# A Mamba-2 layer with a quantised feed-forward layer on eight cores: gate projections last in each group, convolution taps as single steps, every period's order written out, x loaded first

## The chip, the cores and the metric

The kernel runs as one program on the 8 cores of one Trainium2 chip. Cores 0 to 3 are one die, 4 to 7 the other. The time is in device microseconds (us), of the slowest core. The cores don't talk to each other: each computes its own 128 tokens, and the tokens before them as far as it needs them.

## What is computed

The reference, cut to what matters (b = 2 sequences, s = 512 tokens, 512 features, 128 heads of 64, 8 groups of 16 heads, state size 128):

```python
h = x * rsqrt(mean(x * x) + EPS) * norm_w
proj = einsum('bsd,od->bso', h, in_proj_w)             # gate 8192, hid 8192, B 1024, C 1024, dt 128
hBC = silu(causal_conv(hBC, conv_w, conv_b))           # four taps along the tokens
dt = softplus(dt + dt_bias);  A_full = -exp(A_log) * dt
Y_diag = (C B^T * L) @ (hid * dt)                      # inside a chunk of 128 tokens
Y_off = C @ prev_states * exp(A_cs)                    # from the chunks before
y = Y_diag + Y_off + Dp * hid
ygr = y * silu(gate);  ygr = ygr * rsqrt(mean(ygr * ygr, by group) + EPS)
x = layernorm(x + x + einsum('bsd,od->bso', ygr * gnorm_w, out_proj_w))
out = layernorm(x + (silu(x @ gate_proj) * (x @ up_proj)) @ down_proj)   # weights int32, scales by 128 rows
```

## The kernel before

**Tiles.** A core takes a window of four chunks of 128 tokens; the last is its own, three are the past (masked where there is none). The work goes group by group (g = 0 to 7). Every matrix product of the attention half is made of three bf16 matmuls: high times high, high times low, low times high (helper `three`, L479 to L481). So each weight is split into a high part (ScalarE, L1024) and a low part (GpSimd, L2108) before TensorE uses it.

**A group.** `item(g, i)` is one projection into a PSUM bank, in the order of the table ITEMS. Ten of twelve items are convolved (h0 to h7, B, C), two are gates (g0, g1). A convolved item of 512 tokens takes 12 matmuls of 512 columns. Then ScalarE writes bias plus tap 3 (`tap`, L1053), and VectorE adds the other three taps straight from the bank, one instruction each (`conv`, L1558), each waiting for the one before. From the second group on the items use two banks in turn (`item_bank`), so item n may start only when the third tap of item n - 2 has read its bank; a gate's bank is free after one ScalarE instruction (`silu_gate`).

**The rest of a group** is spread over this and the next two periods: `hid_tokens` (transposes), `scores`, `decay_logs`, `states`, `y_diag`, `y_from_state`, `y_channels` (transposes) and `project_out` on TensorE; `x2_weighted`, `m_scores`, `own`, `state_lo`, then `y_diag_sum`, `state_decayed`, `y_state_sum`, `gated` and `y_lo` on VectorE. `gated` (L1671) gives what `y_channels` (L658) transposes; `y_lo` (L1686) gives the low part that `project_out` takes.

**Order.** Nothing schedules this program: each engine's block is a list of calls, and semaphores alone tie the engines together. Periods 2 to 6 are one loop body (`for s in range(2, G - 1)`) on each engine; the start and the last period are written out. VectorE also has work outside the pattern: `scaled` and `ffn_lo` (feed-forward weights, made ahead), `zero_terms` (L1725 to L1730) in period 3 and `scale_parts` (L1735 to L1739) in period 4, both ahead of the taps of h4.

**Start and end.** SP's queue loads four chunks of x (256 KB each), with `w_dt` (256 KB) and `dt_bias` (64 KB) between them, then the units of weights (512 KB, two items each) and small tables. The chunks are squared (ScalarE, L1165), scaled (VectorE, L1765) and transposed (TensorE, L709). After group 7 comes a layer norm (`x1_normed`, transposed at L747), and the feed-forward layer: `scale_rows` (L740), `gate_up`, `down`.

## Time and profile before

| | |
|---|---|
| median of 3 runs | 474.73 us (474.66 to 474.81) |
| the profiled execution, its own time | 473.92 us |
| its span on the slowest core (core 4) | 471.9 us |
| spans of the eight cores | 467.0 to 471.9 us |
| PE / DVE / ACT / POOL busy | 92% / 84% / 81% / 79% |
| mean granted TensorE clock, core 4 | 0.98 of full |

The profile follows one execution, of core 4 where nothing else is said. PE is TensorE, DVE VectorE, ACT ScalarE, POOL GpSimd. A row of the timeline gives the start, the duration, and in brackets how long the engine sat idle before it and what it waited for. "x3" means three such instructions in a row. The granted clock is the share of TensorE's full clock: 1.00 is 2.4 GHz, 0.50 is 1.2 GHz. Instructions of one engine overlap a little, so that what a row lasts is a bit more than the distance to the next row.

### The profile page before, as it was taken

To read this page: it belongs to the slowest core of one execution; us is meant where nothing else is said; L and a number is where in the kernel's file an instruction comes from. 1 tells how busy PE (TensorE), PEld (TensorE's weight loads), DVE (VectorE), ACT (ScalarE), POOL (GpSimd) and SP (SyncE) were. 2 spreads that over 40 slices of the span, in tenths; PEclk is the share of its full clock that TensorE was granted. 3 is DMA by queue.
4 is the path that set the end of the run, shared out by engine and by line. 5 is a ranking of instruction groups with operands and counts; after the bars stand their busy time and mean duration, and the time that the engine had idled before them with its cause. 6 is when DMAs were issued, how large, how long until landed. Compare 5 with 4: busy or idle time off the path is not lost. (4 is left out here: it accounts for less than half of the span.)

```text
span 471.9 us, 8606 instructions; the slowest of 8 cores (467.0 to 471.9 us)
## 1 busy us (share of the span) xinstructions
PE 433.0 (92%) x2867; PEld 238.5 (51%) x2914; DVE 396.7 (84%) x642; ACT 381.1 (81%) x612; POOL 374.0 (79%) x248
## 2 busy tenths in 40 slices
PE   0999888999999898999899999999999999779995
PEld 0645444555455454555355545554655454427763
DVE  2479899799998799899989777977897799886974
ACT  3699868999986996899689998999999899443442
POOL 5779878688999599959798799779999998951430
PEclk9999999999999999999899999999999999877999
DMA  8645742466639443654445446634654443323400
GB/s 224 211 149 175 238 111 80 154 174 199 168 102 266 136 141 130 226 177 130 140 176 131 142 158 222 178 99 152 212 172 148 132 129 101 130 86 113 185 27 22
DMA packets 24379, 71.33 MB, mean 151 GB/s; under 512 B 6147, under 2 KB 6957, under 8 KB 24336
## 3 DMA queue, kind: packets, MB, share of 16 engines
q1 hardware_dynamic: 24336, 70.78, 48.3%
q8 instruction: 24, 0.39, 0.3%
q14 instruction: 19, 0.16, 0.1%
HBM read 70.09 MB, written 0.67 MB: 150 GB/s over the span
## 5 line engine op out<-in xcount | busy, mean ns | idle before, releaser
L2108 POOL TENSOR_TENSOR wr<-wst,wr 128x1024 bf16<-128x1024 f32 x104 | 224.0, 2173 | 13.4 <-ACT wr L1024 13.4
L1558 DVE SCALAR_TENSOR_TENSOR hid<-bank,cparam,hid 128x511 f32<-128x511 f32 (+2 forms) x192 | 142.6, 746 | 21.9 <-ACT hid L1053 16.9
L1024 ACT ACTIVATE wr<-wst 128x1024 bf16<-128x1024 f32 x104 | 107.8, 1054 | 5.6 <-DMA wst<-w_in 3.6
L479 PE MATMUL bank<-hT,wr 128*128 128x512 bf16 (+1 forms) x297 | 106.4, 362 | 3.7 <-DVE hid L1558 2.3
L480 PE MATMUL bank<-hT,wr 128*128 128x512 bf16 (+1 forms) x299 | 107.1, 362 | 0.4
L481 PE MATMUL bank<-hT,wr 128*128 128x512 bf16 (+1 forms) x299 | 107.1, 362 | 0.3
L2124 POOL TENSOR_TENSOR x<-x2f,x 128x512 bf16<-128x512 f32 x48 | 56.4, 1181 | 28.7 <-ACT x L1126 28.7
L1053 ACT ACTIVATE hid<-bank,cparam 128x512 f32<-128x512 f32 x64 | 49.7, 776 | 11.7 <-PE bank L481 10.8
L479 PEld LDWEIGHTS bank<-hT,wr 128*128 128x128 bf16 x304 | 29.8, 98 | 35.5 <-DVE hid L1558 5.1
L481 PEld LDWEIGHTS bank<-hT,wr 128*128 128x128 bf16 x304 | 29.8, 98 | 32.1
L480 PEld LDWEIGHTS bank<-hT,wr 128*128 128x128 bf16 x304 | 29.8, 98 | 29.2 <-issue 0.2
L2115 POOL TENSOR_TENSOR mh<-mf,mh 128x512 bf16<-128x512 f32 x32 | 39.5, 1244 | 5.6 <-ACT mh L1114 5.6
L1060 ACT ACTIVATE hid<-hid 128x512 f32<-128x512 f32 x64 | 37.7, 626 | 0.5 <-DVE hid L1558 0.4
L604 PE MATMUL bank<-ident,hid 128*128 128x128 f32 x256 | 36.2, 274 | 1.4 <-DVE x2f L1605 1.4
L604 PEld LDWEIGHTS bank<-ident,hid 128*128 128x128 f32 x256 | 29.9, 141 | 9.1 <-issue 2.7
L1605 DVE TENSOR_TENSOR x2f<-bank,w_state 128x512 f32<-128x512 f32 x48 | 32.6, 682 | 0.8 <-POOL x L2124 0.4
L1126 ACT ACTIVATE x<-x2f 128x512 bf16<-128x512 f32 x48 | 29.7, 627 | 3.4 <-DVE x2f L1605 3.4
L479 PE MATMUL bank<-wr,hT 128*128 128x512 bf16 x63 | 24.5, 390 | 4.4 <-DVE hid L1558 4.4
L481 PE MATMUL bank<-wr,hT 128*128 128x512 bf16 x63 | 24.5, 389 | 0.2
L481 PE MATMUL bank<-wr,yhl 128*128 128x512 bf16 x63 | 24.4, 387 | 0.2
L480 PE MATMUL bank<-wr,hT 128*128 128x512 bf16 x61 | 23.9, 392 | 0.1
L480 PE MATMUL bank<-wr,yhl 128*128 128x512 bf16 x61 | 23.6, 388 | 0.3
(284 smaller groups left out, 954.4 us busy)
## 6 DMA issues: line engine op xcount, KB each, us to landing
wst<-w_in SPq DMA_DIRECT2D x72, 512.0 KB, 4.7
wst<-w_out SPq DMA_DIRECT2D x32, 512.0 KB, 4.3
fst<-wgu SPq DMA_DIRECT2D x8, 512.0 KB, 5.5
wst<-wgu SPq DMA_DIRECT2D x6, 512.0 KB, 5.3
fw<-sgu SPq DMA_DIRECT2D x4, 512.0 KB, 8.2
wst<-wdn SPq DMA_DIRECT2D x4, 512.0 KB, 5.0
fst<-wdn SPq DMA_DIRECT2D x3, 512.0 KB, 4.7
hid<-x SPq DMA_DIRECT2D x4, 256.0 KB, 5.6
```

The source lines that it names most:

```text
L479: pe.matmul(out_ap, a_hi, b_hi, start=first, stop=False)
L480: pe.matmul(out_ap, a_hi, b_lo, start=False, stop=False)
L481: return pe.matmul(out_ap, a_lo, b_hi, start=False, stop=last)
L604: mm = pe.transpose(token_bank("t", t)[:, i * P:(i + 1) * P], hid[:, g % 2, half * NB // 2 + i, c * P:(c + 1) * P], ident[:, :])
L1024: act.activation(wr[:, 0, n % RS, :], wst[:, r % RW, :], ACT.Copy).then_inc(S["act_Wh"], 1)
L1053: act.activation(o, src, ACT.Identity, bias=cparam[:, g, i, 4:5], scale=cparam[:, g, i, 3:4]).then_inc(S["act_tap"], 1)
L1060: act.activation(o, o, ACT.Silu).then_inc(S["act_hs"], 1)
L1558: dve.scalar_tensor_tensor(out=o, in0=src, scalar=cparam[:, g, i, 3 - d:4 - d], in1=o, op0=ALU.mult, op1=ALU.add).then_inc(S["dve_tap"] if ...
L1605: dve.tensor_tensor(heads(x2f[:, i % 2, :]), heads(token_bank("t", t)[:, :]), half_heads(wst8[:, c, :], g, half), ALU.mult).then_inc(S["dv ...
L2108: pool.tensor_tensor(wr[:, 1, n % RS, :], wst[:, RAW_AT["unit", n] % RW, :], wr[:, 0, n % RS, :], ALU.subtract).then_inc(S["pool_Wl"], 1)
L2115: pool.tensor_tensor(mh[:, 1, qs, :].rearrange("p h i -> p (h i)"), mf[:, q % 2, :], mh[:, 0, qs, :].rearrange("p h i -> p (h i)"), ALU.su ...
L2124: pool.tensor_tensor(x2[:, 1, c, hs], x2f[:, i % 2, :], x2[:, 0, c, hs], ALU.subtract).then_inc(S["pool_X2l"], 1)
```

## The change

- ITEMS puts both gates last: h0 h1 h2 h3 B C h4 h5 h6 h7 g0 g1. The unit of h6 and h7 is loaded and split ahead of the gates' units.
- `conv(g, name, d)` is one tap, and the lists on VectorE call each by itself. In 49 of 160 places something else now stands between a tap and the next of the same item; between first and third tap of 40 items stand 76 other instructions, 31 of them taps of other items, 45 other steps.
- All eight periods are written out on all four engines, each in its own order.
- The loads: x first, then norm_w, two units, the convolution's parameters, then w_dt. At the end of SP's list some feed-forward loads change places.
- `x_normed(0)` no longer waits behind `mean_square_x(3)`; the triangles on GpSimd are made before the first split.

```diff
-ITEMS = ["h0", "h1", "h2", "h3", "B", "C", "h4", "h5", "g0", "h6", "h7", "g1"]
+ITEMS = ["h0", "h1", "h2", "h3", "B", "C", "h4", "h5", "h6", "h7", "g0", "g1"]
...
-            def conv(g, name):
+            def conv(g, name, d):
...
-                dve.wait_ge(S["act_tap"], n + 1)
-                for d in range(1, 4):
-                    if d > 1:
-                        dve.wait_ge(S["dve_tap"], 2 * n + d - 1)
...
+                if d == 1:
+                    dve.wait_ge(S["act_tap"], n + 1)
+                else:
+                    dve.wait_ge(S["dve_tap1" if d == 2 else "dve_tap2"], n + 1)
...
-            for s in range(2, G - 1):
-                p, g, o = s, s - 1, s - 2
-                item(p, 0)
-                y_from_state(o, 1)
-                item(p, 1)
...
+            item(3, 0)
+            hid_tokens(2, 0)
+            y_from_state(1, 0)
+            item(3, 1)
```

**The start of SP's queue**, the difference (hid is where x lands, wst the units of weights, nw norm_w, btmp w_dt):

```order
 L302 UNCONDITIONAL_BRANCH
-L373 DMA hid<-x 128x512
+L373 DMA hid<-x 128x512 x4
+L376 DMA nw<-norm_w 128x4
+L322 DMA wst<-w_in 128x1024 x2
+L379 DMA cparam<-convp 128x400
 L382 DMA btmp<-w_dt 128x512
-L373 DMA hid<-x 128x512
+L322 DMA wst<-w_in 128x1024
 L385 DMA dbias<-dt_bias 128x128
-L373 DMA hid<-x 128x512 x2
-L322 DMA wst<-w_in 128x1024
```

The four chunks of x now stand in one row, and w_dt and dt_bias come after the first two units.

**VectorE, the work outside the pattern.** Before, in period 3, behind the taps of C (zsc, zs_hl: `zero_terms`; hid<-bank0: taps of h4 of group 3, whose bank the gate g0 takes next):

```order
L1605 TENSOR_TENSOR x2f<-bank3,w_state 128x512
L1627 TENSOR_TENSOR sth<-bank6,sth 128x512
L1708 TENSOR_TENSOR fst<-fst,fw 128x1024
L1725 SCALAR_TENSOR_TENSOR zsc<-zq,zsc 128x168
L1728 CAST zs_hl<-zsc 128x168
L1730 TENSOR_TENSOR zs_hl<-zsc,zs_hl 128x168
L1677 TENSOR_SCALAR ms<-ms 128x1
L1558 SCALAR_TENSOR_TENSOR hid<-bank0,cparam,hid 128x511
L1558 SCALAR_TENSOR_TENSOR hid<-bank0,cparam,hid 128x510
L1558 SCALAR_TENSOR_TENSOR hid<-bank0,cparam,hid 128x509
```

Now, between periods 2 and 3, behind the taps of h7 of group 2 (ssp, ssc: `scale_parts`; yt, hh: `own` of group 1; hid<-bank0: the first taps of h0 of group 3):

```order
L2107 CAST ssp<-ssc 128x168
L2108 TENSOR_TENSOR ssc<-ssc,ssp 128x168
L2109 CAST ssp<-ssc 128x168
L2110 TENSOR_TENSOR ssc<-ssc,ssp 128x168
L2111 CAST ssp<-ssc 128x168
L1991 TENSOR_TENSOR yt<-bank3,dsk 128x512
L1992 TENSOR_TENSOR hh<-bank3,hh 128x512
L2097 SCALAR_TENSOR_TENSOR zsc<-zq,zsc 128x168
L2100 CAST zs_hl<-zsc 128x168
L2102 TENSOR_TENSOR zs_hl<-zsc,zs_hl 128x168
L1930 SCALAR_TENSOR_TENSOR hid<-bank0,cparam,hid 128x511
L1930 SCALAR_TENSOR_TENSOR hid<-bank0,cparam,hid 128x510
```

`zero_terms` and `scale_parts` left the places ahead of h4 and stand together where TensorE has the gates of group 2 and then h0 of group 3.

**VectorE, the end of group 7.** Before (bank4 and bank5: halves 0 and 1 of y; L1671: `gated`, half 0 and 1):

```order
L1637 TENSOR_TENSOR bank4<-bank4,yt 128x512
L1637 TENSOR_TENSOR bank5<-bank5,yt 128x512
L1650 TENSOR_TENSOR ytmp<-bank6,ea 128x512
L1650 TENSOR_TENSOR ytmp<-bank7,ea 128x512
L1661 TENSOR_TENSOR bank4<-bank4,ytmp 128x512
L1661 TENSOR_TENSOR bank5<-bank5,ytmp 128x512
L1671 TENSOR_TENSOR yt<-bank4,gate 128x512
L1671 TENSOR_TENSOR yt<-bank5,gate 128x512
L1713 TENSOR_TENSOR wst<-wst,bank0 128x512
L1713 TENSOR_TENSOR wst<-wst,bank1 128x512
L1686 SCALAR_TENSOR_TENSOR yhl<-bank3,gn,yhl 128x128 x4
L1686 SCALAR_TENSOR_TENSOR yhl<-bank2,gn,yhl 128x128 x4
```

Now (L2043: `gated`; L1999: the low part of the second half's state):

```order
L2022 TENSOR_TENSOR ytmp<-bank6,ea 128x512
L2009 TENSOR_TENSOR bank4<-bank4,yt 128x512
L2033 TENSOR_TENSOR bank4<-bank4,ytmp 128x512
L2043 TENSOR_TENSOR yt<-bank4,gate 128x512
L1999 TENSOR_TENSOR sth<-bank7,sth 128x512
L2009 TENSOR_TENSOR bank5<-bank5,yt 128x512
L2022 TENSOR_TENSOR ytmp<-bank7,ea 128x512
L2033 TENSOR_TENSOR bank5<-bank5,ytmp 128x512
L2043 TENSOR_TENSOR yt<-bank5,gate 128x512
L2058 SCALAR_TENSOR_TENSOR yhl<-bank3,gn,yhl 128x128 x4
```

Half 0 is gated before half 1 is summed, no longer seventh of eight; and the scaled feed-forward weights (L1713 before) come after the first `y_lo`.

## Rows read from the trace of the kernel before

**Rows 1.** The page's part 1: engine, busy us, share of the span, instructions.

```profile
...
PE 433.0 (92%) x2867; PEld 238.5 (51%) x2914; DVE 396.7 (84%) x642; ACT 381.1 (81%) x612; POOL 374.0 (79%) x248
```

**Rows 2.** Stretches of the span: busy us by engine (instructions), granted clock, DMA share.

```profile
...
20.00:240.00 220.00, 208.51 (x1268) 110.17 (x1289) 200.23 (x308) 192.32 (x301) 186.37 (x122) 0.99 0.53 159
240.00:380.00 140.00, 138.98 (x865) 75.53 (x880) 115.06 (x195) 128.76 (x210) 125.75 (x82) 1.00 0.53 166
380.00:408.00 28.00, 26.34 (x198) 13.82 (x199) 26.57 (x50) 24.40 (x43) 26.14 (x18) 1.00 0.32 96
408.00:424.70 16.70, 10.95 (x38) 4.54 (x38) 14.15 (x28) 7.10 (x14) 11.56 (x7) 0.77 0.33 120
424.70:466.40 41.70, 40.82 (x462) 29.41 (x465) 31.85 (x44) 17.33 (x28) 11.76 (x5) 0.93 0.26 93
229.40:232.80 3.40, 3.40 (x9) 1.21 (x8) 3.37 (x6) 0.00 (x0) 3.40 (x3) 0.50 0.48 158
```

**Rows 3.** Waits of PE: in total us, times, the longest.

```profile
...
PE bank L479 <- DVE hid L1558: 6.7, 7, 2.0
```

**Rows 4.** Timeline 0 to 24 us: start, us, engine, line; at the end the idle time before.

```profile
...
3.64 0.63 ACT L1165 ACTIVATE gate<-hid 128x512 f32<-128x512 f32 x1 [1.54 <-DMA hid<-x]
...
6.73 0.63 ACT L1165 ACTIVATE gate<-hid 128x512 f32<-128x512 f32 x1 [2.36 <-DMA hid<-x]
...
8.93 0.63 ACT L1165 ACTIVATE gate<-hid 128x512 f32<-128x512 f32 x1 [1.47 <-DMA hid<-x]
...
10.05 0.63 ACT L1165 ACTIVATE gate<-hid 128x512 f32<-128x512 f32 x1 [0.41 <-DMA hid<-x]
...
11.50 3.31 PE L709 MATMUL bank<-ident,hid 128*128 128x128 f32 x16 [11.50 <-DVE hid L1765]
```

**Rows 5.** DMA issues: KB each and us from issue to landing, convolution parameters.

```profile
...
cparam<-convp SPq DMA_DIRECT2D x1, 200.0 KB, 10.6
```

**Rows 6.** Timeline of PE, 156 to 229 us: waits, and one projection's first matmuls.

```profile
...
157.28 0.82 PE L579 MATMUL bank<-mv,sbt 128*128 128x512 bf16 x3 [1.30 <-ACT btok L1094]
...
179.75 0.39 PE L479 MATMUL bank<-wr,hT 128*128 128x512 bf16 x1 [1.62 <-DVE hid L1558]
...
180.84 0.38 PE L481 MATMUL bank<-wr,hT 128*128 128x512 bf16 x1
...
228.58 0.39 PE L479 MATMUL bank<-wr,hT 128*128 128x512 bf16 x1 [1.98 <-DVE hid L1558]
```

**Rows 7.** Timeline of DVE, 170 to 226 us: work outside the periods' pattern.

```profile
...
170.58 3.14 DVE L1708 TENSOR_TENSOR fst<-fst,fw 128x1024 f32<-128x1024 int32 x1
173.65 2.27 DVE L1725 SCALAR_TENSOR_TENSOR zsc<-zq,zsc 128x168 f32<-128x168 int32 x1
...
221.91 2.18 DVE L1735 CAST ssp<-ssc 128x168 bf16<-128x168 f32 x1
...
225.33 0.25 DVE L1737 CAST ssp<-ssc 128x168 bf16<-128x168 f32 x1
```

**Rows 8.** The page's part 5: the tap that ScalarE starts each item with.

```profile
...
L1053 ACT ACTIVATE hid<-bank,cparam 128x512 f32<-128x512 f32 x64 | 49.7, 776 | 11.7 <-PE bank L481 10.8
```

**Rows 9.** Timeline of DVE, 101 to 104 us: three taps and the instruction behind.

```profile
...
101.03 2.31 DVE L1558 SCALAR_TENSOR_TENSOR hid<-bank,cparam,hid 128x511 f32<-128x511 f32 x3
103.26 0.69 DVE L1661 TENSOR_TENSOR bank<-bank,ytmp 128x512 f32<-128x512 f32 x1
```

**Rows 10.** Timeline of DVE and PE, 406 to 425 us: the last group's end.

```profile
...
406.06 1.34 DVE L1637 TENSOR_TENSOR bank<-bank,yt 128x512 f32<-128x512 f32 x2
...
409.79 1.28 DVE L1671 TENSOR_TENSOR yt<-bank,gate 128x512 f32<-128x512 f32 x2
...
410.53 1.97 PE L658 MATMUL bank<-ident,yt 128*128 128x128 f32 x8 [2.58 <-DVE yt L1671]
...
414.13 0.59 PE L479 MATMUL bank<-wr,yhl 128*128 128x512 bf16 x1 [0.67 <-DVE yhl L1686]
...
424.75 1.11 PE L747 MATMUL bank<-ident,acc 128*128 128x128 f32 x4 [1.67 <-DVE acc L1837]
```

More of the change, by code:

```diff
@@ L914, in _ @@
[L914 to L916 removed]
+            item(2, 0)
+            hid_tokens(1, 2)
+            y_from_state(0, 1)
+            scores(1)
+            y_channels(0, 0)
+            decay_logs(1, 0)
+            item(2, 1)
+            item(2, 2)
+            hid_tokens(1, 4)
+            y_diag(0, 1)
+            decay_logs(1, 1)
+            hid_tokens(1, 5)
+            item(2, 3)
+            decay_logs(1, 2)
+            item(2, 4)
@@ new lines, in _ @@
+            y_from_state(1, 0)
+            item(3, 1)
+            hid_tokens(2, 1)
+            item(3, 2)
+            y_diag(1, 0)
+            hid_tokens(2, 2)
+            scores(2)
+            states(1, 1)
+            item(3, 3)
+            item(3, 4)
+            y_from_state(1, 1)
+            y_diag(1, 1)
+            item(3, 5)
+            hid_tokens(2, 4)
+            y_channels(1, 0)
+            decay_logs(2, 0)
+            decay_logs(2, 1)
+            decay_logs(2, 2)
+            item(3, 6)
@@ new lines, in _ @@
+            item(3, 7)
+            project_out(1, 0)
+            project_out(1, 1)
+            hid_tokens(2, 5)
+            states(2, 0)
+            hid_tokens(2, 6)
+            decay_logs(2, 3)
+            y_channels(1, 1)
+            item(3, 8)
+            item(3, 9)
+            hid_tokens(2, 3)
+            hid_tokens(2, 7)
+            project_out(1, 2)
+            project_out(1, 3)
+            y_from_state(2, 0)
+            item(3, 10)
+            y_diag(2, 0)
+            hid_tokens(3, 0)
@@ new lines, in _ @@
+            hid_tokens(3, 1)
+            item(3, 11)
+            item(4, 0)
+            item(4, 1)
+            hid_tokens(3, 2)
+            scores(3)
+            states(2, 1)
+            item(4, 2)
+            y_from_state(2, 1)
+            y_diag(2, 1)
+            hid_tokens(3, 4)
+            decay_logs(3, 0)
+            decay_logs(3, 1)
+            item(4, 3)
+            item(4, 4)
+            decay_logs(3, 2)
+            y_channels(2, 0)
+            decay_logs(3, 3)
+            y_channels(2, 1)
@@ new lines, in _ @@
+            hid_tokens(4, 0)
+            item(g5, 1)
+            states(3, 1)
+            hid_tokens(4, 1)
+            scores(4)
+            y_diag(3, 1)
+            hid_tokens(4, 2)
+            y_from_state(3, 1)
+            item(g5, 2)
+            y_channels(3, 0)
+            decay_logs(4, 0)
+            decay_logs(4, 1)
+            item(g5, 3)
+            item(g5, 4)
+            hid_tokens(4, 4)
+            hid_tokens(4, 5)
+            project_out(3, 0)
+            project_out(3, 1)
@@ new lines, in _ @@
+            decay_logs(4, 2)
+            decay_logs(4, 3)
+            y_channels(3, 1)
+            item(g5, 5)
+            states(4, 0)
+            hid_tokens(4, 6)
+            item(g5, 6)
+            item(g5, 7)
+            project_out(3, 2)
+            hid_tokens(4, 3)
+            item(g5, 8)
+            hid_tokens(4, 7)
+            project_out(3, 3)
+            hid_tokens(g5, 0)
+            item(g5, 9)
+            y_diag(4, 0)
+            states(4, 1)
+            y_from_state(4, 0)
@@ new lines, in _ @@
+            item(g5, 10)
+            hid_tokens(g5, 1)
+            item(g5, 11)
+            item(g6, 0)
+            item(g6, 1)
+            hid_tokens(g5, 2)
+            y_from_state(4, 1)
+            item(g6, 2)
+            y_channels(4, 0)
+            y_diag(4, 1)
+            hid_tokens(g5, 4)
+            decay_logs(g5, 0)
+            scores(g5)
+            item(g6, 3)
+            item(g6, 4)
+            decay_logs(g5, 1)
+            decay_logs(g5, 2)
+            y_channels(4, 1)
@@ new lines, in _ @@
+            decay_logs(g5, 3)
+            project_out(4, 0)
+            project_out(4, 1)
+            hid_tokens(g5, 5)
+            item(g6, 5)
+            item(g6, 6)
+            states(g5, 0)
+            item(g6, 7)
+            hid_tokens(g5, 3)
+            hid_tokens(g5, 6)
+            item(g6, 8)
+            project_out(4, 2)
+            project_out(4, 3)
+            hid_tokens(g5, 7)
+            item(g6, 9)
+            y_from_state(g5, 0)
+            y_diag(g5, 0)
+            hid_tokens(g6, 0)
@@ L917, in _ @@
+            hid_tokens(g6, 1)
+            states(g5, 1)
+            item(g6, 10)
+            y_diag(g5, 1)
+            item(g6, 11)
             hid_tokens(g6, 2)
             scores(g6)
-            decay_logs(g6, 0)
+            y_channels(g5, 0)
+            y_from_state(g5, 1)
             item(g7, 0)
@@ new lines, in _ @@
+            conv(4, "h6", 1)
+            x2_weighted(3, 5)
+            own(3, 0)
+            conv(4, "h6", 2)
+            conv(4, "h6", 3)
+            add_out(2)
+            conv(4, "h7", 1)
+            state_lo(3, 0)
+            conv(4, "h7", 2)
+            conv(4, "h7", 3)
+            y_diag_sum(3, 0)
+            ffn_lo(2)
+            scaled(3)
+            state_decayed(3, 0)
+            y_state_sum(3, 0)
+            gated(3, 0)
+            own(3, 1)
+            conv(g5, "h0", 1)
```

1633 lines of the change are left out of this document (1124 added, 509 removed).

## The prediction

> **What bounds the kernel now.** I read the page's busy shares first: PE is busy for 433.0 us, 92% of the span [rows 1]. No other engine is so full, so the time is PE's work plus the stretches in which PE waits. Then I cut the span into stretches [rows 2] and subtracted PE's busy time from each. Between 20 and 240 us PE is idle for 220.0 - 208.5 = 11.5 us, between 240 and 380 us for 1.0 us, between 380 and 408 us for 1.7 us, between 408 and 424.7 us for 5.8 us, and in the feed-forward layer (424.7 to 466.4 us) for 0.9 us. Ahead of all that PE does nothing until 11.50 us [rows 4]. Behind it, a layer norm and a store take 5.5 us that nothing here touches. Those idle times, 11.5 + 12.5 + 1.7 + 5.8, are all that a new order can win, with what the clock costs: from 229.4 to 232.8 us it is granted at 0.50, and between 408 and 424.7 us at 0.77 on average [rows 2].
>
> Third, what PE waits for. Its largest cause after the start is the third tap of a convolution, 6.7 us in 7 waits [rows 3]. Single waits [rows 6]: 1.30 us at 157.28 for B's transposes on ACT, 1.62 us at 179.75 and 1.98 us at 228.58 for DVE. The last two are the gate g0, which takes the bank of h4. DVE was late there because ahead of h4's taps it had `scaled` (3.14 us) and then `zero_terms` (from 173.65 on) or `scale_parts` (from 221.91 on) [rows 7].
>
> The last view is the rhythm. Twelve matmuls of one projection stand 0.217 us apart (179.75 to 180.84 are five) [rows 6], so an item is 2.6 us of PE. Its bank is free after ScalarE's tap, 0.78 us [rows 8], and three taps, 2.23 us from the first to the next instruction [rows 9], with some 0.3 us of handing over: 3.3 us. Two banks give item n 2.6 us (item n - 1) plus whatever other PE work stands between. So each pair of items needs 0.7 us of other work, more if DVE is behind. That is what the written-out order deals out anew.
>
> **Start: -2.3 us.** The chunks of x reach ScalarE at 3.64, 6.73, 8.93 and 10.05 us [rows 4]. With nothing between two chunks the step is 1.12 us; with w_dt between it is 3.09, with dt_bias 2.20. If the extra time was all those two loads', the fourth chunk now lands at 3.64 + 3 x 1.12 = 7.0 us; if they cost only their bytes (256 and 64 KB at 1.12 us per 256 KB, 1.4 us), at 8.65. I take 7.8, midway: 2.25 us earlier. x_normed(0) also no longer waits for the fourth chunk's square: the wait from landing to PE's first transpose was 11.50 - 10.05 = 1.45 us, now two DVE instructions, about 1.0. So PE starts 2.7 us earlier. Against it: w_dt comes behind 2.2 MB. The parameters of the convolution, with 3.3 MB ahead, landed at 6.9 + 10.6 = 17.5 us [rows 5]; in proportion w_dt lands at about 12.5, and with its two conversions (an estimate of 1 us each, from 0.78 us for ScalarE's instruction of that size [rows 8]) is ready at 14.5 to 16, about when the first projection ends (PE's start 8.8, transposes 3.3, projection with its copies 3.9: 16.0). A wait of 0 to 1 us; I take 0.4. Ends: -3.3 and -1.0.
>
> **Middle, 20 to 380 us: -6.0 us.** Of 12.5 us of idle time I give back 8.0: the waits of g0 (3.6 us) go, since a gate now follows h6 and h7 and DVE's extra work is elsewhere; the wait at 157.28 goes (1.3), as in that period three projections and four other steps now stand between `scores` and the second `decay_logs`, not two and two; and of the 7.6 us that are left I take four tenths, 3.1, since the `hid_tokens` and `decay_logs` that stood in rows between two items are now dealt out singly, which fills some gaps and not others. New waits: `scale_parts` and `zero_terms` now stand together ahead of the taps of h0 of group 3. Counted from the end of h7 of group 2, DVE has h7's taps (3.3), four steps (2.4), both blocks (8 instructions), `own` (1.2) and h0's taps (2.3), and PE reaches h2, which takes h0's bank, after four items (10.4) and six small steps (one `project_out` of 6 x 0.217, one `y_from_state` of 3 x 0.217, four `hid_tokens`), some 3.7 us: 14 us against 17. The blocks took 3.7 and 4.2 us in the trace, where their first instructions lasted 2.27 and 2.18 us; but one of the same 168 columns took 0.25 us [rows 7]. At the long price h2 waits 3 us, at 0.3 us each not at all: I take 1.5. `scaled(1)`, 3.1 us, stands between the second and third tap of C, whose bank h5 takes: 1.0. The taps also get a little shorter. Dependent taps follow each other 0.74 us apart [rows 9], independent instructions of 0.68 us 0.60 apart (two `gated`: 1.28) [rows 10]; where something else stands between them, 49 times, some 0.11 us may go, 5.4 us of DVE. PE rarely waits for DVE, so I count a tenth of that, 0.5. Sum: -8.0 + 2.5 - 0.5 = -6.0. Ends of the term: 0 and -10.
>
> The Trainium skill, page "VectorE: DVE Perf Modes", section "The DRAIN you can't avoid", speaks against that half microsecond: it says the pipeline flush between two instructions can't be skipped by leaving out the semaphore. The trace doesn't show such a flush in full, with starts 0.60 us apart for 0.68 us of duration. By the page the splitting of taps would bring nothing and the predicted time would be 0.5 us longer.
>
> **Clock in the middle: -1.0 us.** The 3.4 us at half clock begin 0.8 us after the wait of 1.98 us and cost half their length, 1.7 us. If that wait goes, they probably go too, unless the new one between periods 2 and 3 brings the same: 0 to -1.7.
>
> **380 to 408 us: -1.0 us.** The last projection is now a gate, so DVE's taps end an item earlier, and of 1.7 us of waiting I take 1.0 (0 to -1.6).
>
> **End of group 7: -3.5 us.** Before, both halves go through four DVE steps each in turn, from 406.06 to 411.07, and PE waits 2.58 us for the first `gated`, then 0.67 us for `y_lo` [rows 10]. Now half 0 is gated while PE still makes half 1, and behind PE's last product three DVE steps of 0.6 us remain, of which `scale_rows` and half 0's transposes hide one: the wait falls from 2.58 to about 1.0, and `y_lo` of half 0 hides in it, so 0.67 goes. Shorter idle may also keep the clock: 16.7 us at 0.77 cost up to 3.8. I count 1.2 of it. Together 1.6 + 0.7 + 1.2 = 3.5; ends -1.0 (waits only move) and -6.0 (clock kept). The 1.67 us for the layer norm at 424.75 stay: it is one chain.
>
> **Feed-forward: 0.** PE is busy for 40.8 of 41.7 us and its work is the same. Between the transposes of x1 and `x1_sums` the `scale_rows` are gone, and PE waits there for a copy and a subtraction, 1.5 us, but the same 4 matmuls are missing: -1.0 to +1.5.
>
> **Sum:** 473.9 - 2.3 - 6.0 - 1.0 - 1.0 - 3.5 = 460.1 us for the profiled execution. The median of the runs lies 0.8 above it (474.73 to 473.92), so 461.0.
>
> **Rivals.**
> - *Only start and end gain.* Every freed wait in the middle comes back at another item, as each item now has its own neighbours. For it: DVE is busy for 200.2 of the first 220 us [rows 2], so there is little slack to move. Against: between 240 and 380 us the same engine is busy for 115 of 140, and PE waits for 1.0 us only. Start, 380 to 408 and end remain: 474.7 - 6.8 = 467.9 us.
> - *Slower: the foreign steps inside the taps hold the banks.* 45 steps that are no taps stand between first and third taps, 0.6 us or more each, 28 us in all. Each that comes when PE is already due at that bank is a wait of its whole length, and a wait of 2 us can bring the half clock. It turns the sign once over 11 of them reach PE (11 x 0.6 = 6.8, what start and end give). With half, 23, it is +14 + 1.7 - 6.8: 483.6 us. For it: in the middle the two banks leave 0.7 us of play. Against: most of these steps stand where PE has other work ahead of the next item.
> - *No change.* The same with 11 of them: 474.7 us.
> - *More.* All ends together but the feed-forward: 474.7 - 22.6 = 452 us.
>
> **Chances.** Forecast (454.5 to 466) 0.62; start and end only (466 to 473.8) 0.20; no change 0.05; slower 0.09; more than forecast 0.04. About 0.2% (0.95 us) is what a measurement of this kernel can tell from no change. So faster 0.86, same 0.05, slower 0.09. The range of 454.5 to 470 leaves out 0.04 below and 0.16 above.
>
> **What would show it.** PE's first transpose at 8.3 to 9.8 us; no wait of g0 over 0.5 us; a wait of h2 in period 3 of up to 3 us, or none; PE busy 94 to 96% of the span; one wait near 1 us for the last `gated`. Wrong would be: PE idle between 20 and 380 us still over 10 us, long waits for the third tap behind `x2_weighted` or `own`, or a clock of 0.50 in the middle on most cores.

## The result

| | before | after |
|---|---|---|
| median of the runs beside each other | 474.77 us (474.66 to 476.35) | 462.72 us (461.63 to 464.56) |
| the profiled execution, its own time | 473.92 us | 463.79 us |
| its span on the slowest core | 471.9 us (core 4) | 461.7 us (core 3) |

The ratio is 0.9742 (95% interval 0.9705 to 0.9779): 12 us faster. A second measurement (e5 below) gave 462.0 us and 0.9720 (0.9697 to 0.9744). Some executions of any of these kernels run in a slower state, at a lower clock on part of the cores, and the ratios leave them out (of e11 four of six).

Part 1 of the page of the changed kernel answers to [rows 1]:

```profile
...
PE 436.0 (94%) x2914; PEld 239.6 (52%) x2914; DVE 376.5 (82%) x642; ACT 378.3 (82%) x610; POOL 371.5 (80%) x248
```

VectorE has the same 642 instructions and is busy for 20 us less. That is the first thing to explain, since the change leaves every one of them as it was. (PE has 2914 matmuls in both; the trace of core 4 before lacks the records of 47, so 433.0 against 436.0 us is not more work.)

The stretches of the changed kernel that answer to [rows 2] (columns as there):

```profile
...
20.00:240.00 220.00, 218.02 (x1333) 114.61 (x1332) 189.99 (x317) 196.37 (x308) 184.47 (x118) 0.99 0.55 165
240.00:380.00 140.00, 139.39 (x883) 75.07 (x879) 120.08 (x207) 130.58 (x215) 129.52 (x86) 1.00 0.55 161
380.00:399.00 19.00, 17.57 (x128) 8.85 (x125) 17.79 (x33) 14.25 (x27) 17.58 (x13) 1.00 0.25 72
399.00:412.20 13.20, 9.45 (x34) 3.37 (x34) 7.98 (x21) 5.97 (x13) 9.18 (x6) 0.87 0.52 171
412.20:456.20 44.00, 40.99 (x465) 30.22 (x465) 31.04 (x47) 19.98 (x31) 14.94 (x6) 0.92 0.28 93
```

PE's idle time from 20 to 380 us fell from 12.5 to 2.6 us. Part of that is not real: each missing record before leaves a hole of about 0.05 us, 2.0 us in all. In gaps over 0.12 us, which leave the holes out, it fell from 10.3 to 2.4 us. In the feed-forward layer, now 44.0 us instead of 41.7, it rose from 0.9 to 3.0. PE's waits up to 399 us, against 6.7 us for hid alone before [rows 3]:

```profile
...
PE bank L479 <- DVE hid L1930: 1.1, 2, 0.6
PE bank L479 <- DVE sth L1999: 0.8, 1, 0.8
```

And PE's timeline from 396 to 447 us, the rows with a wait, answering to [rows 10]:

```profile
...
396.96 0.38 PE L479 MATMUL bank<-sth,cT 128*128 128x512 bf16 x1 [0.81 <-DVE sth L1999]
...
400.01 0.66 PE L658 MATMUL bank<-ident,yt 128*128 128x128 f32 x4 [1.12 <-DVE yt L2043]
...
401.37 0.38 PE L479 MATMUL bank<-wr,yhl 128*128 128x512 bf16 x1 [0.71 <-DVE yhl L2058]
...
412.23 0.91 PE L747 MATMUL bank<-ident,acc 128*128 128x128 f32 x4 [1.66 <-DVE acc L2209]
...
414.60 0.42 PE L815 MATMUL bank<-x1T,pick 128*96 128x128 bf16 x2 [1.46 <-ACT x1T L1378]
...
446.75 0.40 PE L793 MATMUL bank<-hf,pick 128*96 128x128 bf16 x4 [1.49 <-DVE hf L2233]
```

The wait for the first `gated` is 1.12 us instead of 2.58. The last two waits are new.

**An account of the span.** To see where the time went I took four things from each trace, as the mean of its eight cores. *Start*: the time of PE's first transpose. *Waits*: all gaps over 0.12 us between PE's instructions after that. *Clock*: for every stretch up to PE's last instruction in which less than the full clock was granted, its length times the missing share (so 3.4 us at 0.50 are 1.7; a wait inside such a stretch is counted in both). *Rest*: what is left of the span. The three stretches of waits are cut at the scores of group 7 and at the first x1 transpose.

| mean of 8 cores, us | span | start | waits up to group 7's scores | waits to x1's transpose | waits behind | clock | rest |
|---|---|---|---|---|---|---|---|
| before | 469.4 | 11.2 | 9.3 | 7.3 | 0.7 | 7.5 | 433.4 |
| after | 459.3 | 9.0 | 3.1 | 5.3 | 3.0 | 4.8 | 434.2 |
| e1, start alone | 468.6 | 9.5 | 9.5 | 7.4 | 0.7 | 8.1 | 433.5 |
| e2, gates last alone | 518.8 | 11.7 | 41.1 | 8.6 | 0.6 | 25.0 | 431.8 |
| e3, end alone | 471.7 | 11.4 | 9.1 | 8.3 | 0.7 | 7.5 | 434.7 |
| e5, after again | 459.6 | 9.4 | 3.3 | 5.4 | 3.0 | 4.7 | 433.9 |
| e6, feed-forward part of before | 465.6 | 9.5 | 3.3 | 10.7 | 0.7 | 7.3 | 434.2 |
| e7, four steps back | 469.4 | 9.2 | 9.9 | 5.1 | 3.0 | 8.3 | 433.9 |
| e8, taps in threes | 467.8 | 9.3 | 9.0 | 6.0 | 3.0 | 4.7 | 435.8 |
| e9, feed-forward order of before | 459.8 | 9.1 | 3.1 | 7.3 | 0.6 | 5.5 | 434.3 |
| e10, steps 10 us earlier | 473.2 | 11.2 | 10.1 | 7.5 | 0.6 | 9.4 | 434.4 |
| e11, gates last, VectorE adapted | 492.2 | 11.1 | 25.2 | 8.3 | 0.5 | 10.0 | 437.0 |

PE's work is the same in all of them, and the rest moves little, by 1.3 us at most but for e2 (431.8), e8 (435.8) and e11 (437.0), whose rests nothing here explains in full. So the change is worth 2.2 us at the start, 5.9 of waits and 2.7 of clock, less 0.8 in the rest: 10.1 us of the mean span. Of the waits, the first stretch gave 6.2 us and the end 2.0, and the feed-forward layer took 2.3 back. Of the 6.2 us, 2.5 came before 90 us, in groups 0 and 1 (4.4 to 1.9), and 3.9 between 155 and 250 us (4.2 to 0.2); behind that 0.5 was lost. The medians differ by 2 us more. The slowest core alone does not make that, as the two slowest differ by 10.2 us as well. The profiled execution of before was shorter than most of its kernel, and that of the changed kernel longer: over the 16 executions of before beside e5 the mean span is 470.7 us, not 469.4, and over the changed kernel's four it is 458.8, not 459.3.

### The profile page after: what moved, and what is told of

Same layout as the page of the kernel before. It is cut to its first block, busy times and chain, and to the rows that moved or that the text cites. A ratio compares the mean times of both kernels' runs of the same rounds, so it can differ in the third digit from the quotient of the medians.

```text
span 461.7 us, 8651 instructions; the slowest of 8 cores (456.8 to 461.7 us)
## 1 busy us (share of the span) xinstructions
PE 436.0 (94%) x2914; PEld 239.6 (52%) x2914; DVE 376.5 (82%) x642; ACT 378.3 (82%) x610; POOL 371.5 (80%) x248
## 4 chain that ended last, share of the span: by engine, by line
PE 83%; issue 5%; ACT 4%; DVE 4%; POOL 1%; DMA 1%; SPq 0%; POOLq 0%; ACTq 0%; DVEq 0%
PE bank L479 24%; PE bank L481 23%; PE bank L480 23%; PE bank L604 6%; PE bank L658 1%; PE bank L740 1%; PE bank L579 1%; DMA hid<-x 1%; ACT wr L1168 1%; DVE btmp L1930 1%; PE bank L497 1%; PE bank L500 1%; DVE x2f L1977 1%; PE bank L709 1%; PE bank L493 1%
## 5 line engine op out<-in xcount | busy, mean ns | idle before, releaser
L2784 POOL TENSOR_TENSOR wr<-wst,wr 128x1024 bf16<-128x1024 f32 x104 | 221.1, 2146 | 18.7 <-ACT wr L1168 18.7
L1930 DVE SCALAR_TENSOR_TENSOR hid<-bank,cparam,hid 128x511 f32<-128x511 f32 (+2 forms) x192 | 141.0, 744 | 23.6 <-ACT hid L1197 20.3
L479 PE MATMUL bank<-hT,wr 128*128 128x512 bf16 (+1 forms) x304 | 109.6, 365 | 1.5 <-DVE hid L1930 1.1
L480 PE MATMUL bank<-hT,wr 128*128 128x512 bf16 (+1 forms) x304 | 109.7, 365 | 0.0
L481 PE MATMUL bank<-hT,wr 128*128 128x512 bf16 (+1 forms) x304 | 109.7, 365 | 0.0
L2800 POOL TENSOR_TENSOR x<-x2f,x 128x512 bf16<-128x512 f32 x48 | 56.5, 1184 | 16.5 <-ACT x L1270 16.4
L2791 POOL TENSOR_TENSOR mh<-mf,mh 128x512 bf16<-128x512 f32 x32 | 37.7, 1193 | 5.3 <-ACT mh L1258 5.3
L604 PE MATMUL bank<-ident,hid 128*128 128x128 f32 x256 | 37.2, 276 | 0.9 <-DVE x2f L1977 0.6
L479 PE MATMUL bank<-wr,yhl 128*128 128x512 bf16 x64 | 24.8, 387 | 1.3 <-DVE yhl L2058 0.7
L480 PE MATMUL bank<-wr,yhl 128*128 128x512 bf16 x64 | 25.0, 391 | 0.0
L481 PE MATMUL bank<-wr,yhl 128*128 128x512 bf16 x64 | 25.0, 391 | 0.0
L479 PE MATMUL bank<-wr,hT 128*128 128x512 bf16 x64 | 24.3, 380 | 0.0
L480 PE MATMUL bank<-wr,hT 128*128 128x512 bf16 x64 | 24.3, 379 | 0.0
```

The lines of the kernel that those rows point to most:

```text
L479: pe.matmul(out_ap, a_hi, b_hi, start=first, stop=False)
L480: pe.matmul(out_ap, a_hi, b_lo, start=False, stop=False)
L481: return pe.matmul(out_ap, a_lo, b_hi, start=False, stop=last)
L604: mm = pe.transpose(token_bank("t", t)[:, i * P:(i + 1) * P], hid[:, g % 2, half * NB // 2 + i, c * P:(c + 1) * P], ident[:, :])
L1930: dve.scalar_tensor_tensor(out=o, in0=src, scalar=cparam[:, g, i, 3 - d:4 - d], in1=o, op0=ALU.mult, op1=ALU.add).then_inc(S[("dve_tap1", ...
L2784: pool.tensor_tensor(wr[:, 1, n % RS, :], wst[:, RAW_AT["unit", n] % RW, :], wr[:, 0, n % RS, :], ALU.subtract).then_inc(S["pool_Wl"], 1)
```

## The experiments

The first group took one part of the change to the kernel before: e1, e2 and e3 were measured beside it (475.5 us), and e11, a repair of e2, later beside it on another chip (474.8 us).

**e1: the start alone.** On SP and at the head of VectorE and GpSimd:

```diff
 load_x(0)
-load_w_dt()
 load_x(1)
-load_dt_bias()
 load_x(2)
 load_x(3)
+load_norm()
 load_unit(0)
...
-mean_square_x(3)
 x_normed(0)
+mean_square_x(3)
```

> The kernel before with nothing but the new start: the four loads of x first on SP, then the norm weights, and the splits of w_dt, the doubling and GpSimd's triangles in their new places; every later order as before. Theory (all that the start gains reaches the end, since PE is what the time goes by from the first transpose on): the first transpose at 8.8 us instead of 11.5, the steps 2.7 us earlier, and the time 2.7 us below the 474.8 of before, 472.1 (ratio 0.9943). Rival (the later loads or GpSimd's first halves are then late, so that groups 0 and 1 take the gain back): 473.5 to 474.8, with a new wait of PE for a half of a unit or of the hid tiles before 60 us.

Measured: 473.53 us, ratio 0.9962 (0.9944 to 0.9981), that is 1.8 us faster (0.9 to 2.7). PE's first transpose came 1.8 us earlier in the mean of the cores (11.24 to 9.46). The theory holds in the main: what the start gains reaches the end. Its size was judged by one core: before started at 11.50 us on core 4, but at 10.8 on three others, and the mean is 11.2. The rival had a part too: two of the eight cores had a new wait before 60 us (1.36 us at 33.20 on core 5, for VectorE; 1.25 at 32.34 on core 6, for GpSimd's half of a unit), 0.4 us in the mean, and 1.8 us lies between the two forecasts.

**e2: the gates last, nothing else.** With the units, their halves and ScalarE's gates and taps in that order.

```diff
-ITEMS = [..., "h4", "h5", "g0", "h6", "h7", "g1"]
+ITEMS = [..., "h4", "h5", "h6", "h7", "g0", "g1"]
```

> The kernel before with nothing but the gates as the last two items of each group: ITEMS as in the change, the units, the halves and ScalarE's gates and taps in that order, all else as before (start, taps in threes, zero terms and scale parts together, end). Theory: the 6.7 us in which PE waited for hid (the wait under h7, seven times about 0.95 us) go, and the idle time between the first item of group 2 and 380 us falls by 5 to 7 us; the tail's transposes of h7 are asked for earlier too. Time 468 to 470. Rival 1 (the wait only moves: with h6 and h7 earlier VectorE is late for h7's taps under another name): 473 to 475. Rival 2 (the whole middle's gain came from the new order of the periods, of which the place of the gates is a small part): 472 to 474, the wait for hid going and others (masked products, states) growing.

Measured: 522.7 us, ratio 1.099 (1.0964 to 1.1016), 47 us slower. No theory had this. VectorE and PE at 211 us:

```profile
...
208.83 2.30 DVE L1558 SCALAR_TENSOR_TENSOR hid<-bank,cparam,hid 128x511 f32<-128x511 f32 x3
216.38 0.70 DVE L1637 TENSOR_TENSOR bank<-bank,yt 128x512 f32<-128x512 f32 x1 [5.25 <-PE bank L481]
```

```profile
...
211.19 0.41 PE L479 MATMUL bank<-wr,hT 128*128 128x512 bf16 x1 [5.10 <-DVE hid L1558]
```

Counted from 0, item 10 needs the bank of item 8. That used to be g0, which ScalarE reads once; now it is h6, and h6's taps stand behind `own(g, 1)` on VectorE. PE waits 5.1 us for them. `y_diag` is queued behind that item on PE, so VectorE in turn waits 5.25 us for it, with h7's taps behind. Waits of PE for hid are 39.4 us in 18, and the clock loses 25 us in place of 7.5. So this prices the new place of the gates with VectorE's old order, and not the place of the gates as such.

**e11: the same, with VectorE brought up to it.**

```diff
             m_scores(g, 2)
+            conv(p, "h6")
             state_decayed(g, 0)
...
             own(g, 1)
-            conv(p, "h6")
+            conv(p, "h7")
             y_diag_sum(g, 0)
-            conv(p, "h7")
```

> e2 (gates last, nothing else: 522.7 us, with one wait of PE of 5.1 us in each group ahead of the tenth item, whose bank h6's taps had not freed) with VectorE's taps brought up to fit: those of h6 directly behind m_scores(g, 2) and ahead of own(g, 0), those of h7 ahead of y_diag_sum(g, 0), the same in group 1 and group 7, and PE's item 10 of group 0 behind the first token transposes of hid. Theory (the place of the gates is worth nothing by itself, since it takes away the two items in which VectorE had time for h6's taps, and gains only with taps that come earlier): PE's waits of 5.1 us go and the time falls by 40 to 50 us, to 470 to 480. Rival (something else in the period, ScalarE's tap of h6 or the order of PE's token transposes, holds h6 as long): 490 to 520 still.

Measured: ratio 1.0443 (1.0402 to 1.0483), some 496 us. The 5.1 us waits went, and 26 us of the 47 with them. Waits of 0.6 to 2.0 us for hid remain, 16.2 us in 18 times. The theory's time (470 to 480) was missed. The time lies in the rival's range (490 to 520), but not for its reason, as the item that had waited 5.1 us for h6's taps now waits 0.63 (at 193.03). This repair is half of one.

**e3: the end of group 7 alone.** PE's list from group 7's first `decay_logs` to its last y, with those of ScalarE, VectorE and GpSimd. PE's core of it:

```diff
-states(g7, 0)
...
-states(g7, 1)
...
-y_diag(g7, 0)
-y_diag(g7, 1)
-y_from_state(g7, 0)
-y_from_state(g7, 1)
+states(g7, 0)
...
+y_from_state(g7, 0)
+y_diag(g7, 0)
+states(g7, 1)
+y_diag(g7, 1)
+y_from_state(g7, 1)
```

> The kernel before with nothing but the new order of PE, ScalarE, VectorE and GpSimd between group 7's first decay logs and its last y, up to the first product of the last projection. Theory: the 16.8 us from PE's last product of the states to the first x1 transpose become 13.3 to 14.5, so 2.3 to 3.5 us are gained and the time is 471.3 to 472.5. Rival (the end was gained by what the earlier orders left done: the squares of group 6, the output's halves and the decay logs are late without them): 474 to 475, with a new wait of PE between 400 and 410 us for the masked scores or for own_hi.

Measured: 477.56 us, ratio 1.0032 (1.0013 to 1.0052), 1.5 us slower. PE from 391 to 429 us:

```profile
...
391.11 0.63 PE L604 MATMUL bank<-ident,hid 128*128 128x128 f32 x4 [1.37 <-DVE x2f L1605]
...
411.14 0.38 PE L479 MATMUL bank<-sth,cT 128*128 128x512 bf16 x1 [0.80 <-DVE sth L1627]
...
414.19 0.66 PE L658 MATMUL bank<-ident,yt 128*128 128x128 f32 x4 [1.12 <-DVE yt L1671]
...
416.06 1.20 PE L740 MATMUL bank<-yout,pick_unit 63*128 63x512 bf16 x2 [1.21 <-DVE wst L1713]
```

The wait for `gated` is 1.12 us as in the changed kernel, but 0.80 and 1.21 us are new and the 1.37 was 0.94. By the account the waits between the scores of group 7 and x1's transposes rose from 7.3 to 8.3. The theory's gain did not come; the rival's time did, though with other waits than it named. So my measure of the end was wrong too: from PE's last product of the states to L747 the changed kernel is 3.5 us shorter, but that stretch begins elsewhere in the work.

The next ones changed the changed kernel: e7, e8 and e6 beside it (e5, 462.0 us), e9 later on another chip.

**e5: the changed kernel again.**

> The changed kernel once more, as the measure for the three that run beside it on one chip: 461.6 to 464.6, as found. If the granted clock of cores 2 and 3 again stands at 0.81 for some 15 us in part of the executions, those are the ones above 463.

Measured: 462.0 us (461.67 to 463.03). The one execution above 463 is the profiled one, and the clock of 0.81 is not in it: so an execution can be above 463 without it, and whether it makes others slower stays open.

**e7: four steps of VectorE back in their places.**

```diff
-scale_parts()
 own(1, 1)
-zero_terms()
...
+scaled(2)
+zero_terms()
 conv(3, "h4", 1)
...
-scaled(2)
...
+scaled(3)
+scale_parts()
 conv(4, "h4", 1)
...
-scaled(3)
```

> The changed kernel with four steps of VectorE back where they were: scaled(2) and the zero terms ahead of the taps of h4 in period 3, scaled(3) and the scale parts ahead of those in period 4; nothing else. Theory (VectorE is at its limit there, and these steps stood beside GpSimd's operations and took 3.1 to 4.3 us instead of 1 to 2): they take over 2.5 us each again, VectorE's taps are late, and PE waits 1.5 to 4 us more for hid in these periods; the time is 1.5 to 4 us above the changed kernel's. Rival (PE's order there has the slack to hide them): within 0.5 us of it.

Measured: 475.01 us, ratio to before 0.9991 (0.9974 to 1.0008). 13 us slower than the changed kernel: the whole gain is gone, and the theory had 4 us at most. Twice PE waits long, 3.32 us at 168.94 and 3.72 at 222.60 (core 2); the waits grow by 6.6 us and the clock's loss by 3.6, as after each of the two the clock was 0.50 for 3.4 or 6.8 us on every core. The first of them, and VectorE ahead of it, on core 2:

```profile
...
168.94 1.09 PE L604 MATMUL bank<-ident,hid 128*128 128x128 f32 x4 [3.32 <-DVE x2f L1977]
```

```profile
...
161.03 1.22 DVE L2080 TENSOR_TENSOR fst<-fst,fw 128x1024 f32<-128x1024 int32 x1
162.16 1.29 DVE L2097 SCALAR_TENSOR_TENSOR zsc<-zq,zsc 128x168 f32<-128x168 int32 x1
163.49 1.09 DVE L2100 CAST zs_hl<-zsc 128x168 bf16<-128x168 f32 x1
164.61 2.14 DVE L2102 TENSOR_TENSOR zs_hl<-zsc,zs_hl 128x168 bf16<-128x168 f32 x1
166.68 1.52 DVE L1930 SCALAR_TENSOR_TENSOR hid<-bank,cparam,hid 128x511 f32<-128x511 f32 x2
168.11 0.68 DVE L1977 TENSOR_TENSOR x2f<-bank,w_state 128x512 f32<-128x512 f32 x1
```

5.6 us of steps stand ahead of what PE needs. The kernel before had the same steps in the same places and waited 1.62 and 1.98 us [rows 6]. I take it that its PE list left more room there; no run shows that by itself.

**e8: the taps in threes again.**

```diff
-conv(3, "h4", 1)
-conv(3, "h4", 2)
 x2_weighted(2, 4)
+conv(3, "h4", 1)
+conv(3, "h4", 2)
 conv(3, "h4", 3)
```

> The changed kernel with VectorE's taps in threes again: the first two taps of each item stand directly ahead of its third, whatever stood between them now directly ahead of the three. Theory (splitting the taps saved next to nothing, the busy time of VectorE's taps is the same): within 0.5 us of the changed kernel. Rival (the steps between the taps hide ScalarE's delay, and the interleaving is what took PE's waits away): 2 to 5 us slower, with PE waiting for hid again.

Measured: 471.88 us, ratio to before 0.9924 (0.9898 to 0.9951), 10 us slower than the changed kernel; the rival's reading was right and even its range (2 to 5) too small. PE's waits:

```profile
...
PE bank L479 <- DVE hid L1930: 6.4, 10, 1.1
PE bank L604 <- DVE hid L1930: 1.0, 1, 1.0
```

From a tap to a tap that depends on it VectorE takes 0.78 us from start to start, to any other instruction 0.67 (means over the taps of hid that run back to back, in both kernels). VectorE's busy time grew by 5 us, PE's waits by 6.3 and the rest by 1.9. My reading is that PE feels the first tap, which now starts where only the third had to. That is not shown: the version with all three at the first one's place wasn't tried.

**e6: the feed-forward part of before, with its loads.** All engines from `y_channels(g7, 0)` on, and SP's last loads.

> The changed kernel with the feed-forward part in the order of the kernel before on all engines and on SP, from group 7's y_channels on: the scale rows 12 and 13 between the x1 transposes and the sums, VectorE's scalings and GpSimd's halves as they were. Theory (the 2.3 us that the changed kernel lost between the first x1 transpose and the end are two new waits of that order, 1.46 us of PE for ScalarE's x1T and 1.49 us for a hidden_lo that stood beside GpSimd): both waits are gone and the time is 2.0 to 2.5 us below the changed kernel's, 459.5 to 460.7. Rival (the loss is in the clock and in what the earlier gain left undone: the raw weights arrive no earlier, so the feed-forward part waits for loads instead): the time stays within 0.7 us of the changed kernel's, with a wait of PE for a scaled half or of VectorE for a load in place of them.

Measured: 469.90 us, 8 us slower than e5. The theory's two waits went (0.7 us of waits behind x1's transpose in place of 3.0), but those ahead of it rose from 5.4 to 10.7. VectorE at 387 us:

```profile
...
393.10 1.28 DVE L2085 TENSOR_TENSOR wst<-wst,bank 128x512 f32<-128x512 int32 x2 [5.70 <-DMA wst<-wdn]
```

`load_zero_terms` stood ahead of the weights 7 on SP and held them; in the changed kernel `scaled(7)` comes sooner than it did before.

**e9: the same without the loads.**

```diff
 x1_transposed()
+scale_rows(12)
+scale_rows(13)
 x1_sums()
 gate_up(0)
-scale_rows(12)
 gate_up(1)
-scale_rows(13)
```

> The changed kernel with the feed-forward part of the kernel before on PE, ScalarE, VectorE and GpSimd, as in e6, but with SP's loads in the changed order: in e6 the zero terms stood ahead of the raw weights 7 and their load waited, VectorE's scaled(7) waited 5.70 us for its weights, and PE 5.2 us for the states. Theory (the feed-forward order of the change is the worse one: in e6 the stretch from the first x1 transpose to PE's end had 0.6 us of PE's waits instead of 2.9 and was 42.1 to 42.4 us long instead of 43.9): the 5.70 us wait is gone, and the time is 1 to 2 us below the changed kernel's 462.0, ratio to the kernel before 0.968 to 0.970. Rival (with the loads kept as changed, a raw unit or the zero terms come late in the feed-forward part, and the gain is eaten by that): 461.5 to 463, ratio 0.972 or more.

Measured: 463.8 us, ratio 0.976 (0.9734 to 0.9785). The theory had it 1 to 2 us faster than the changed kernel, and that it is not. Whether it is slower stays open: it is 1.8 us above e5, but on another chip, the two intervals overlap, and the changed kernel's first four executions took 461.63 to 464.56 us. The waits behind x1's transpose fell from 3.0 to 0.6 us, as expected. But those ahead of it rose from 5.4 to 7.3 (PE's `scale_rows` waited 0.80 and 1.68 us for VectorE), and the clock lost 0.8 more. So the 2.3 us that the feed-forward layer lost and the end's gain look like one exchange: with the old order both are gone. No version was found that beats the changed kernel.

**e4 and e12: VectorE beside GpSimd.** In the kernel before, `scaled` lasted 3.14 us and `zero_terms`' first instruction 2.27 us [rows 7]; in the changed kernel, at 115.94 and 133.62 us:

```profile
...
115.94 1.22 DVE L2080 TENSOR_TENSOR fst<-fst,fw 128x1024 f32<-128x1024 int32 x1
...
133.62 0.80 DVE L2107 CAST ssp<-ssc 128x168 bf16<-128x168 f32 x1
134.45 0.33 DVE L2108 TENSOR_TENSOR ssc<-ssc,ssp 128x168 f32<-128x168 f32 x1
```

GpSimd of the kernel before, beside the `scaled` of 3.14 us at 170.58:

```profile
...
170.50 5.23 POOL L2108 TENSOR_TENSOR wr<-wst,wr 128x1024 bf16<-128x1024 f32 x2
```

Over the shortest duration of each such instruction (VectorE, no operand read from PSUM) in any run, those of before last 22.9 us longer in all, those of e5 4.5. That is 18 of the 20 us by which VectorE's busy time fell. Both experiments put instructions behind the last one of the changed kernel: VectorE works on 128x512, and GpSimd adds 128x1024 beside it.

> The changed kernel with a measurement behind its last instruction: GpSimd adds two tensors of 128x1024 six times, each after the one before; beside it VectorE adds 128x512 eight times with both operands in SBUF, then eight times with one operand in PSUM; once GpSimd is done, three times each again. Theory (a VectorE operation with all operands in SBUF does not go beside a GpSimd operation but ends only with it): in the first stretch the SBUF additions take as long as GpSimd's own operations or end at their ends, 1.5 to 4 us each, against 0.6 to 0.7 us alone, and those with a PSUM operand take the same beside GpSimd as alone. Rival (both share bandwidth evenly): each SBUF addition is slowed by one factor, 1.2 to 2, without regard to where GpSimd's operations end, and those with a PSUM operand by a part of it. Rival 2: no difference, and the long operations of the kernel before had waited for something else.

> The changed kernel with a second measurement behind its last instruction: GpSimd adds 128x1024 twelve times, and beside it VectorE adds 128x512 six times with one operand in PSUM, five times with two operands in SBUF and the result in PSUM, and multiplies 128x512 five times from SBUF to SBUF by a constant; when GpSimd is done VectorE takes the last two kinds twice again, and then GpSimd adds once alone. In e4, with all operands in SBUF, the two took turns: seven additions of VectorE lasted 2.27 us each instead of 0.69, each ending 0.5 us after one of GpSimd's, and GpSimd's next lasted 2.22 us. Theory (only an operation of VectorE with two inputs in SBUF takes turns with GpSimd): those with an operand in PSUM last 0.69 us beside GpSimd as alone, and so does the multiplication with one input, those with two inputs in SBUF last over 2 us wherever their result goes; GpSimd's addition alone lasts 1.7 to 1.8 us. Rival 1 (every operation of VectorE that has SBUF on all sides takes turns): the multiplication lasts over 2 us too, and the addition into PSUM 0.69. Rival 2 (GpSimd's addition lasts 2.2 us alone as well: it is VectorE alone that waits).

e4, VectorE's additions from SBUF to SBUF (beside GpSimd until 472, alone at 478.87). Those with an operand in PSUM came only when GpSimd was done, so e4 says nothing of them, and e12 puts them first:

```profile
...
463.11 9.89 DVE L2785 TENSOR_TENSOR ytmp<-acc 128x512 f32<-128x512 f32 x5
473.03 5.73 DVE L2785 TENSOR_TENSOR ytmp<-acc,bank 128x512 f32<-128x512 f32 x8
478.87 2.15 DVE L2785 TENSOR_TENSOR ytmp<-acc 128x512 f32<-128x512 f32 x3
```

e12, one operand in PSUM, then two in SBUF with the result in PSUM, then a constant times one in SBUF; the last two rows with GpSimd idle:

```profile
...
458.39 4.28 DVE L2786 TENSOR_TENSOR ytmp<-acc,bank 128x512 f32<-128x512 f32 x6
462.70 11.43 DVE L2788 TENSOR_TENSOR bank<-acc 128x512 f32<-128x512 f32 x5
474.17 10.12 DVE L2790 TENSOR_SCALAR ytmp<-acc 128x512 f32<-128x512 f32 x5
484.39 1.43 DVE L2788 TENSOR_TENSOR bank<-acc 128x512 f32<-128x512 f32 x2
485.86 0.89 DVE L2790 TENSOR_SCALAR ytmp<-acc 128x512 f32<-128x512 f32 x2
```

With an operand in PSUM an addition takes 0.71 us beside GpSimd. With both in SBUF it takes 2.29 instead of 0.71, and the multiplication 2.02 instead of 0.45. So my theory of two inputs was too narrow, and rival 1's half on the result in PSUM wrong: of these, those that read no PSUM took turns, wherever they wrote. GpSimd's addition took 1.89 us alone at the end of e12. The Trainium skill, page "SBUF — State Buffer", section "Who interferes with whom", names as the cause a pair of ports that the two engines share under an exclusive lock: a VectorE instruction with two SBUF inputs contends for it with a GpSimd instruction that reads SBUF, and so does one in a two-port mode (`tensor_scalar` can be one). The trace agrees: 2.29 us against 0.71, and 2.02 against 0.45.

**e10: the long steps where GpSimd is idle.** In the kernel before:

```diff
             y_lo(o, 0)
+            if 3 <= s <= NE:
+                scaled(s - 1)
+            if s == 3:
+                zero_terms()
+            if s == 4:
+                scale_parts()
             x2_weighted(g, 3)
...
             state_lo(g, 0)
-            if 0 <= s - 1 < NE:
+            if s == 2:
                 scaled(s - 1)
-            if s == 3:
-                zero_terms()
-            if s == 4:
-                scale_parts()
```

> The kernel before with four steps of VectorE some 10 us earlier: scaled(2) with the zero terms and scaled(3) with the scale parts stand behind y_lo(o, 0) of periods 3 and 4, where GpSimd was idle from 158.99 to 164.08 us and from 207.50 to 212.35, and no longer ahead of h4's taps; the same work, all else as before. Theory (these steps are long only because GpSimd works beside them): scaled takes 1.2 us instead of 3.14, the zero terms 0.9 instead of 3.65 and the scale parts 1.9 instead of 4.24, VectorE is busy for 7 to 9 us less, PE's waits for hid at 179.75 (1.62 us) and 228.58 (1.97 us) go, and with them what the 0.50 clock behind them costs: 2 to 5 us faster, 470 to 473. Rival (they last as long there too, since GpSimd's next operation starts under them; or the taps of h3 are late instead and PE waits there): within 1 us of the kernel before, or slower by up to 3.

Measured: 477.1 us, ratio 1.0044 (1.0025 to 1.0063), 2.1 us slower. The first half of the theory held: the steps are short, and the waits at 179.75 and 228.58 gone.

```profile
...
159.70 1.22 DVE L1708 TENSOR_TENSOR fst<-fst,fw 128x1024 f32<-128x1024 int32 x1
160.83 0.33 DVE L1725 SCALAR_TENSOR_TENSOR zsc<-zq,zsc 128x168 f32<-128x168 int32 x1
...
162.33 2.31 DVE L1558 SCALAR_TENSOR_TENSOR hid<-bank,cparam,hid 128x511 f32<-128x511 f32 x3
```

```profile
...
162.56 0.63 PE L658 MATMUL bank<-ident,yt 128*128 128x128 f32 x4 [0.58 <-DVE x2f L1605]
...
164.70 0.29 PE L479 MATMUL bank<-hT,wr 128*128 128x132 bf16 x1 [1.51 <-DVE hid L1558]
```

But h3's taps are now 2 us later, and PE waits for them: 0.58 and 1.51 us, and as much in the next period. That is the rival, in reason and range. The clock lost 1.9 us more than before (9.4 for 7.5): on every core 3.4 us at 0.50 follow one of the 1.51 us waits or both. By the comparison with the shortest durations VectorE's instructions lasted 6.4 us less than before (16.5 over, not 22.9), and it bought nothing: here the place decided, not the sum.

## Why the prediction was right, and where it was not

The forecast was 461.0 us, and 462.7 was measured; the likeliest case is the one that came. The sum itself was made for the profiled execution: 460.1 us, where 463.79 came, so that of 13.8 us forecast 10.1 were gained. Most of the difference is the feed-forward layer. By its steps:

- **PE is the bound, and waits are what can be won.** Right. The rest of the account is 433.4 us before and 434.2 after. But the 12.5 us of idle time that the middle was reckoned from had 2.0 us of missing records in it.
- **Start, -2.3.** 2.2 in the mean of the cores; 1.8 by e1. PE's first transpose came at 8.78 us on core 3 (7.8 to 9.7 on the eight), and no wait for w_dt (0.4) followed.
- **Middle, -6.0.** Waits up to group 7's scores fell by 6.2 us in the mean, and PE's gaps over 0.12 us from 20 to 380 us by 8.0 on the profiled cores. The sum was right, its terms were not, so that it came out right is in part luck. Of the gain 2.5 us lies before 90 us, where I named no wait. The new waits of 1.5 us for the blocks and 1.0 for `scaled(1)` did not come: away from GpSimd the scale parts took 2.0 us in all and `scaled(1)` 1.22. The long and the short price were both in the trace, and I took the middle without asking what made the difference; GpSimd's row at the same time would have told. The 0.5 us for the taps' splitting is the largest miss: taken back, it costs 10 us (e8), though with that the taps also start later. The 5.4 us of VectorE's time that it rests on were right (5 by e8); the tenth of them that should reach PE was not. By the rule of the flush (the Trainium skill, page "VectorE: DVE Perf Modes", section "The DRAIN you can't avoid") the sum would have been 0.5 us longer and so by chance nearer. The traces speak for the splitting all the same: the tap that depends on a tap starts 0.78 us after it, anything else 0.67.
- **Cause of the middle's gain.** I gave it to the place of the gates and to the extra steps' new places. Alone the first costs 47 us (e2), or some 21 with VectorE's taps brought up to it (e11), and a move of the second to a place of my choosing costs 2 (e10); taken back, the second costs 13 (e7). So I take the gain to be that of orders that fit each other on four engines; no run splits it further. That the forecast of the sum held shows that PE's idle time was the right store to draw on; it does not show which edit drew on it.
- **Clock in the middle, -1.0.** The part of the clock's loss up to group 7's scores fell from 0.9 to 0.7 us in the mean, and in e5 to 0.2. The term was mis-sized: the half clock at 229.4 us that it prices was seen on core 4, and six of the eight cores had none there.
- **380 to 408, -1.0.** Not met: 1.7 us of idle became 1.4, in a stretch cut shorter.
- **End of group 7, -3.5.** The waits fell by 2.0 us and the clock's loss there by 2.1 (from 3.4 to 1.3 in the mean); `gated` 2.58 to 1.12 as forecast. That `y_lo`'s 0.67 would hide in it was wrong: 0.71 stayed. And e3 shows that this order brings nothing by itself.
- **Feed-forward, 0 (-1.0 to +1.5).** The step that failed most: +2.3 us, outside its own range. I saw the wait for x1T (up to 1.5, it is 1.46 at 414.60). I did not see the second, 1.49 us at 446.75, for a `hidden_lo` that lasted until GpSimd's instruction beside it had ended:

```profile
...
444.26 2.35 DVE L2233 TENSOR_TENSOR hf<-fsg,hf 128x256 bf16<-128x256 f32 x1
```

```profile
...
444.04 2.28 POOL L2874 TENSOR_TENSOR x2f<-wst,x2f 128x1024 bf16<-128x1024 f32 x1 [2.65 <-ACT x2f L1358]
```

- **The rivals.** "Slower by foreign steps inside the taps" was the reverse of what e8 shows: undoing the interleaving costs 10 us. "Only start and end" would have been 467.9; the middle is what gained.

## What to carry to other kernels

Add up, per core, the first matmul, TensorE's gaps, the clock's loss and the rest, with the missing records left out of the gaps. As far as the rest is constant over the variants, each edit can be judged by the other terms. In a hand-ordered program of several engines an edit's worth belongs to the whole order: a piece taken out cost 10 to 13 us (e8, e7), a piece of the orders put in alone cost 1.5 to 47 us (e3, e10, e2), and only the start, put in alone, gained (e1, 1.8 us). And when an instruction has two durations in one trace, look at what the neighbouring engine does at that moment before taking the mean of them.
